# GpSimd adds the carried state to a quad's scan input one product later

**Profiler page.** The page is one execution under the profiler, slowest core; times in us unless marked ns, Lnnn a source line. Parts: engine busy times, 40 slices in busy tenths (PEclk is TensorE's granted clock), DMA queues, the critical chain, the costliest instruction groups (busy, mean ns, idle before and its releaser), DMA issues.

```text
span 2410.1 us, 33907 instructions
## 1 busy us (share of the span) xinstructions
PE 2180.3 (90%) x11323; PEld 1586.7 (66%) x11352; DVE 2209.5 (92%) x1783; ACT 1641.0 (68%) x4349; POOL 1792.9 (74%) x1631
## 2 busy tenths in 40 slices
PE   7999999557998989898989898989898989898999
PEld 3667767445757576767676766666666667676756
DVE  6899898999999999999999999999999999999930
ACT  3778877656767676767676767676777777676722
POOL 0122210778899998999999989899999999999932
PEclk9999999557999999999999999999999999999999
DMA  4334335221222121212131313131313131313000
GB/s 151 109 112 142 103 107 186 87 77 56 84 61 90 52 92 49 93 53 95 46 105 36 106 36 105 36 105 36 108 33 118 35 107 40 101 40 105 18 14 13
DMA packets 90452, 189.15 MB, mean 78 GB/s; under 512 B 12206, under 2 KB 45614, under 8 KB 90278
## 3 DMA queue, kind: packets, MB, share of 16 engines
q1 hardware_dynamic: 76454, 153.44, 19.3%
q0 software_dynamic: 9216, 25.17, 4.5%
q10 hardware_dynamic: 4608, 8.39, 0.9%
HBM read 143.47 MB, written 43.50 MB: 78 GB/s over the span
## 4 chain that ended last, share of the span: by engine, by line
DVE 47%; issue 19%; PE 16%; POOL 13%; ACT 3%; DMA 2%; DVEq 0%; POOLq 0%; SPq 0%; ACTq 0%
DVE psum L1321 35%; POOL work L691 9%; DVE work L1334 6%; PE psum L773 4%; PE psum L869 3%; PE psum L887 2%; PE psum L881 2%; DVE work L1253 1%; DMA work<-token_r,work 1%; DVE work L1244 1%; PE psum L909 1%; POOL work L672 1%; PE psum L800 1%; PE psum L790 1%; POOL work L675 1%
## 5 line engine op out<-in xcount | busy, mean ns | idle before, releaser
L691 POOL TENSOR_TENSOR work<-work 128x1024 f32<-128x1024 f32 x512 | 1227.1, 2401 | 66.6 <-DVE psum L1321 36.2
L1321 DVE TENSOR_TENSOR_SCAN psum<-psum,work 128x1024 f32<-128x1024 f32 x512 | 1171.6, 2288 | 0.0
L1148 ACT ACTIVATE psum<-work,small 128x255 f32<-128x255 f32 x2048 | 845.9, 458 | 0.0
L909 PE MATMUL psum<-ident,work 128*128 128x128 f32 x4096 | 598.1, 294 | 196.3 <-DVE work L1334 195.9
L909 PEld LDWEIGHTS psum<-ident,work 128*128 128x128 f32 x4096 | 500.0, 151 | 381.6 <-DVE work L1334 230.9
L1334 DVE TENSOR_TENSOR work<-psum,work 128x1024 f32<-128x1024 f32 x512 | 625.3, 1221 | 43.4 <-DVE psum L1321 1.9
L881 PE MATMUL psum<-work,ffw 128*128 128x256 f32 x2816 | 651.0, 380 | 0.8 <-ACT work L1093 0.8
L881 PEld LDWEIGHTS psum<-work,ffw 128*128 128x128 f32 x2816 | 517.0, 190 | 67.4 <-issue 6.7
L1064 ACT ACTIVATE small<-psum 128x4 f32<-128x4 f32 x448 | 77.2, 172 | 445.1 <-DVE work L1334 444.0
L887 PE MATMUL psum<-ffw,work 128*128 128x512 f32 x704 | 323.4, 593 | 0.0
L869 PE MATMUL psum<-outw,work 128*128 128x512 f32 x512 | 250.6, 626 | 0.0
(11 more groups left out here) (108 smaller groups left out, 1573.6 us busy)
## 6 DMA issues: line engine op xcount, KB each, us to landing
work<-bc SPq DMA_DIRECT2D x128, 512.0 KB, 4.4
work<-chan SPq DMA_DIRECT2D x64, 512.0 KB, 3.4
chan<-work SPq DMA_DIRECT2D x32, 512.0 KB, 4.6
chan<-work SPq DMA_DIRECT2D x16, 1024.0 KB, 7.6
work<-widx SPq DMA_DIRECT2D x16, 512.0 KB, 4.8
out<-work ACTq DMA_DIRECT2D x32, 256.0 KB, 2.0
ffw<-in_wT SPq DMA_DIRECT2D x2, 2048.0 KB, 11.0
work<-ids_a SPq DMA_DIRECT2D x8, 256.0 KB, 3.6
```

Source lines behind the costliest of these rows:

```text
L691: ins = nc.gpsimd.tensor_tensor(dbu[at % ND], dtu[pair % 2][:, e % 2, :].rearrange("p (a t) -> p a t", a=1).broadcast_to([P, QN, TB]), b_r ...
L909: mm = nc.tensor.matmul(p_yt[:, e % 2, b2, :], hc[at % NG][:, i, P * b2:P * b2 + P], ident[:], is_transpose=True, start=(q % QP == 0 and i ...
L1148: nc.scalar.activation(hq[at % 2][:, i, 1:TB], tiles[pair % 2][:, e % 2, 0, 1:TB], ACT.Exp, scale=a_neg[:, n:n + 1]).then_inc(da_ready, 1)
L1321: nc.vector.tensor_tensor_scan(h, h, dbu[at % ND].rearrange("p i t -> p (i t)"), 0.0, ALU.mult, ALU.add).then_inc(scanned, 1)
```

**Old kernel.**

| what | value |
|---|---|
| time, median of 3 runs | 2410.33 us (2409.25 to 2410.66) |
| time of the profiled execution | 2411.94 us |
| its span | 2410.1 us |
| busy: DVE | 2209.5 us (92%) |
| busy: PE | 2180.3 us (90%) |
| busy: POOL | 1792.9 us (74%) |
| busy: ACT | 1641.0 us (68%) |
| 1400 to 1600 us: DVE, PE, POOL busy | 195.34, 187.48, 177.78 us of 200 |

**Reference program.**

```
def step(h, inp):
    dt_t, B_t, C_t, u_t = inp
    dA = jnp.exp(dt_t[..., None] * A)
    h = dA * h + (dt_t * u_t)[..., None] * B_t[:, None, :]
    y_t = jnp.sum(h * C_t[:, None, :], axis=-1) + D_param * u_t
    return (h, y_t)
```

**Modification.** In chunks that carry a state, GpSimd now issues the product of quad `at` and then the small add of quad `at - 1`; before, it issued the product of quad `at` and then the add of the same quad. The last add of a sequence is issued ahead of the first product of the next chunk, and the last of all in the slot behind the last quad.

```diff
                 if q < QP and q % 2 == 0:
                     pool.wait_ge(b_loaded[g], 16 * (c + 1))
+                if at > 0 and not carries(c):
+                    add_carried(at - 1)
                 if q % QP == 0:
...
                 ins.then_inc(dbu_product, 1)
-                pool.wait_ge(head_ready, PAIRS * carry_chunk(c) + pr + 1)
+                add_carried(at - 1)
+
+            def add_carried(at):
+
+                c, q = divmod(at, QUADS)
+                if not carries(c):
+                    return
+                e, g = quad(q)
+                pool.wait_ge(head_ready, PAIRS * carry_chunk(c) + q // QP + 1)
                 pool.wait_ge(dbu_product, QUADS * carry_chunk(c) + q + 1)
                 n = NS * e + QN * g
                 first = dbu[at % ND][:, :, 0:1]
...
                     scan_input(at // QUADS, at % QUADS)
+                elif at == QUADS * NB:
+                    add_carried(at - 1)
                 for name, c, n, piece in jobs(POOL_PLAN, at):
```

**Predicted.** The prediction took VectorE to bound the stage. It summed 2410.3 - 3 (earlier residual DMA) + 4 (new scan waits) to about 2411 us, range 2404 to 2421.

**After the run.** The kernel needs nearly the same time, 0.19% less.

| | before | after |
|---|---|---|
| median | 2410.49 us (20 runs) | 2406.23 us (20 runs) |
| lowest to highest | 2408.76 to 2412.48 us | 2403.15 to 2408.60 us |
| span of the profiled execution | 2410.1 us | 2406.3 us |

The ratio of the runs is 0.9981, with a 95% interval of 0.9975 to 0.9987: 4.3 us by the medians, 3 to 6 us by the interval. The change makes the kernel slightly faster.

The account below looks back on a forecast made before the run.

Parts of the forecast that it names:

- VectorE bounds the stage; the scan never waited for its input: Scan stage: VectorE's 512 scans have no idle time ahead; its other waits are nearly all for the residual's indirect DMA.
- The bubble of 0.145 us goes, 0.15 to 0.2 us a quad: GpSimd's add, 448 times: its wait for its own product to drain should go, 65 to 90 us of GpSimd in all.
- The residual's DMA comes sooner, 3 us: VectorE's waits for the residual's indirect DMA: GpSimd issues it earlier, counted as a gain of 3 us.
- The ceiling of 8.4 us: Most that earlier residual DMAs could give VectorE: waits of 24.9 us, without one of 16.5 us.
- The 16.5 us wait: One VectorE wait for the residual's DMA, said to have another cause early in the stage and left out of the gain.
- 0.3 us of new scan waits in each of 14 carrying chunks, 4 us: VectorE's scan in carrying chunks: inputs ready one product later, nearly offset by saved bubbles, counted as a loss of 4 us.
- 2.1 us of lateness: Quad made at 682.95: unshifted, its add would follow the product ending at 690.26 and come 2.1 us late for its scan.
- 2.3 to 4 us of saved bubbles: GpSimd, 15 to 20 quads since it last was fully ahead: 0.15 to 0.2 us saved each, nearly cancelling the lateness.
- The warning behind that term: Scan input becomes ready one product later, while GpSimd's lead falls to about one quad during each chunk's feed-forward multiplies.
- The other side: GpSimd waits for ScalarE at the multiplies, bubbles not regained: 2437 us at worst, 2420 if half; slower by over 0.2%: 0.29.

**Why the prediction was wrong.**

It said about 2411 us, no change, 2404 to 2421; the time was 2406.23 us. The time lies in the range. The forecast change, a loss of 0.7 us, was a gain of 4.3 us, and the interval of 3 to 6 us leaves no room for a loss.

**The main cause of the outcome.** VectorE bounds the scan stage, and in seven chunks or more its statistics waited up to 0.6 us each for the indirect DMA that adds the residual, because GpSimd, which issues that DMA, came to it late. GpSimd used to wait for each product to finish (the drain) before it added the carried state to it; with another quad's product between the two there is nothing to wait for. GpSimd issues the DMA sooner (681.59 in place of 686.10 us in one chunk), and the seven waits of 2.7 us in all vanish. By the spacing of the scans, which also has the shorter waits and what each costs beside its idle time, it is 4.0 us, less 0.9 us that came back as waits for PE. Issuing only that DMA sooner, with the adds untouched, left the same waits and the same distance from first to last scan (1871.48 against 1871.43 us, 1874.70 before), and was 1 to 5 us faster than before.

**"VectorE bounds the stage; the scan never waited for its input": right**, and still so after the change: 0.0 us of idle time ahead of the scan. That its other waits there are nearly all for the residual's DMA was misread: up to 2300 us they were 2.7 of 6.3 us.

**"The bubble of 0.145 us goes, 0.15 to 0.2 us a quad": right.** Where GpSimd has nothing else to do between them, products followed each other at 2.65 us and now do at 2.46 us. The Trainium skill, GPSIMD Engine Reference, section Instruction dispatch, says that an instruction's completion holds back what waits on its semaphore and not the next GpSimd instruction. By that rule, the trace agrees: the add that waited for its own product stood idle 0.145 us, and behind another quad's product it starts with none.

**"The residual's DMA comes sooner, 3 us": right in kind and nearly in size.** The profile's waits fell by 2.9 us (24.9 to 22.0), the last scan moved 3.3 us against the first, and the median 4.3 us with an interval of 3 to 6. The ceiling of 8.4 us that it was counted from was wrong. The 16.5 us wait that was set apart as lying early in the stage lies in the tail (at 2328 us) and hardly changed, 16.3 us; and 5.7 of the remaining 8.4 us is a second wait of the tail, at 2335 us, which stayed too. Only 2.7 us of waits were in the stage, so a count of 3 came near in part by luck.

**The step that failed: "0.3 us of new scan waits in each of 14 carrying chunks, 4 us".** Measured: none. The forecast weighed 2.1 us of lateness, at the eighth quad of the third chunk, against 2.3 to 4 us of saved bubbles, so its own numbers left slack all through that range, and still it priced a wait. In the trace that quad's product was 4.02 us sooner and its scan 0.46, GpSimd's lead grew by 3.56 us, and the slack there was 1.98 us. But that is not the tightest quad. At the fifth quad the same count gives 2.50 us of lateness, and 2.0 to 2.6 us in twelve of the 14 chunks with a carried state, which the low end of the saved bubbles, 2.3 us, would not have covered in most of them. GpSimd's lead there grew by 3.0 to 3.4 us, and that did. The least slack of a chunk, worked out from adds and scans in the trace, was 0.72 us or more in all but the first of the 14; in that one it was 0.22 us. It is small but never gone, and slack that is not used up costs nothing. With the term at zero the sum would have been 2410.3 - 3 = 2407 us.

**The warning behind that term was sound.** With the late add and 0.13 of the 0.19 us of drain put back, the scan waited 10.3 us for GpSimd and the kernel took 2419.17 us, 8.8 more than before. So the late add without most of the saving is a loss; the change pays because the same edit quickens GpSimd by more. The other side had been that GpSimd would wait for ScalarE at the multiplies in place of the bubbles, at 2437 us, or 2420 with half of 2.1 us lost in each of 14 chunks (its own terms give 2422). In the changed kernel these waits rose only from 69.5 to 78.9 us. That the kernel with the drain put back came out near 2420 us, with some 1.05 us lost in eleven of the chunks, is by another cause, and the nearness is luck.

**Where the rest of GpSimd's gain went.** The 65 us of bubbles reached the end as about 4. GpSimd's waits for a free buffer rose from 36.2 to 90.3 us. Leaving the adds out, which frees GpSimd further, raised them to 100.2 us; the kernel took 2405.52 us, inside the changed kernel's spread, though in its trace the scans took 1.3 us less from first to last, at one wait for PE.

Open: whether the 1 us between the scans' 3.3 us and the medians' 4.3 us is anything but spread of the runs. The spans of the two profiled executions were 3.8 us apart: 0.35 us at the first scan already, ahead of anything the change touches, 3.3 us over the scans, and 0.2 us behind them. Open too is why a lighter GpSimd frees VectorE of the wait for PE in the kernel without the adds.

**What to carry to other kernels.**

An instruction that waits for its own engine's last result can pay a drain (0.145 us each time on GpSimd here); put independent work between them, and then check the other end: the result is later for its consumer by that work. Compare the two per item and over the longest stretch in which the producer falls back, at the item where its lead is smallest, not on the average; if the slack stays positive everywhere the lateness costs nothing, and if it does not each stretch pays it again.

When the producer is not the bottleneck, look for the small transfers that it issues for the bottleneck. Here the gain that the trace shows ran through one DMA per chunk, and moving that issue alone is a simpler way to the same waits.

**What the runs showed of the hardware.**

Behind an indirect DMA, GpSimd's records grow without its pace changing, as long as nothing waits. The kernel after, in the third chunk, behind the DMA at 681.59 us:

```profile
685.30 2.92 POOL L693 TENSOR_TENSOR work<-work 128x1024 f32<-128x1024 f32 x1
687.61 0.77 POOL L712 TENSOR_TENSOR work<-work,small 128x4 f32<-128x4 f32 x1
687.75 2.91 POOL L693 TENSOR_TENSOR work<-work 128x1024 f32<-128x1024 f32 x1
```

A product is recorded with 2.92 us and an add with 0.77, against 2.35 and 0.19 ahead of the DMA, yet the products still start 2.45 us apart. In the kernel before, the add waited for such a long product, and the next product started 3.22 us after it (687.33 to 690.55) and not 2.65. So a drain just behind an indirect DMA costs some 0.57 us more than elsewhere, and GpSimd's busy time and means (the add's went from 200 to 308 ns) don't compare between the two kernels.

The residual's DMA, 128 rows of 2 KB added into SBUF, took 5.05 us from its issue record to its landing in the chain shown, and 4.7 to 5.1 us over all 32 of them in the kernel before. The Trainium skill, DMA: Bandwidth & Descriptors, section Anatomy of one DMA, fits 2.0 us plus the bytes over 436 GB/s to DMAs issued by GpSimd; for 262144 bytes that would be an estimate of 2.6 us. The measurement is nearly twice that, and it decides; how much of it belongs to the indirect rows or to the adding, no run here shows.
